# A new instruction order for one pipeline step on TensorE, ScalarE, VectorE, GpSimd and the DMA queue

## The diff under test

Each engine's list for one step is put in another order, and the loop is cut at another place, so that a call can belong to the step before or after. On TensorE, leaving the cut aside, five things differ: `feed_mean` comes ahead of `proj(1,1)`, `feed_var` ahead of `proj(1,2)`, `feed_w2` behind `proj(0,4)`, `proj(0,5)` ahead of the second `scores`, and with it the banks of j = 5 and the table `PJ_BEFORE`. ScalarE, VectorE and GpSimd get new lists too, and the sync engine renews the weight banks in the order 1, 2, 0, 3, 4, 5, 6, 7 where it was 4, 2, 6, 3, 0, 1, 5, 7. No call is added or dropped.

```diff
--- before.py
+++ after.py
@@ -851,9 +851,9 @@
         hid = sb("hid", [P, 3, T])
 
         PJ, SO, TP, FB = 0, (2, 4), 6, 7
-        PJ_BANK = ((0, 1, 0, 1, 0, 0, 1, 1), (0, 1, 0, 1, 1, 1, 0, 0))
-        PJ_BEFORE = {(0, 1): (0, 1, 4), (0, 2): (0, 0, 0), (0, 3): (0, 0, 1), (0, 4): (0, 0, 2), (1, 5): (0, 0, 3), (0, 5): (0, 0, 4), (0, 6): (0, 1, 5), (1, 0): (0, 0, 5), (1, 1): (0, 0, 6), (1, 2): (0, 1, 0), (1, 3): (0, 1, 1), (1, 6): (0, 1, 2), (0, 7): (0, 1, 3), (1, 7): (0, 1, 6), (1, 4): (1, 0, 7), (0, 0): (1, 1, 7)}
-        PJ_FIRST = (0, 0, 0, 0, 1, 1, 0, 0)
+        PJ_BANK = ((0, 1, 0, 1, 0, 1, 1, 1), (0, 1, 0, 1, 1, 0, 0, 0))
+        PJ_BEFORE = {(1, 1): (0, 0, 6), (1, 2): (0, 1, 0), (1, 3): (0, 1, 1), (1, 6): (0, 1, 2), (0, 7): (0, 1, 3), (1, 7): (0, 1, 6), (1, 4): (1, 0, 7), (0, 0): (1, 1, 7), (0, 1): (0, 1, 4), (0, 2): (0, 0, 0), (0, 3): (0, 0, 1), (0, 4): (0, 0, 2), (0, 5): (0, 0, 3), (1, 5): (0, 0, 4), (0, 6): (0, 0, 5), (1, 0): (0, 1, 5)}
+        PJ_FIRST = (0, 0, 0, 0, 1, 0, 0, 0)
         PJ_ENTRY = (1, 4)
 
 
@@ -987,15 +987,15 @@
                     with sp.Fori(2, 7) as i:
                         for t in range(TT):
                             copy_v(layer * B + i, t)
+                    renew(layer + 1, 1)
+                    renew(layer + 1, 2)
+                    renew(layer + 1, 0)
+                    renew(layer + 1, 3)
                     renew(layer + 1, 4)
-                    renew(layer + 1, 2)
+                    renew(layer + 1, 5)
                     renew(layer + 1, 6)
-                    renew(layer + 1, 3)
-                    renew(layer + 1, 0)
-                    renew(layer + 1, 1)
-                    renew(layer + 1, 5)
+                    renew(layer + 1, 7)
                     copy_v(layer * B + 7, 0)
-                    renew(layer + 1, 7)
                     copy_v(layer * B + 7, 1)
                     copy_v(layer * B + 8, 0)
                     copy_v(layer * B + 8, 1)
@@ -1082,18 +1082,18 @@
 
                 def step(m, s):
                     after, u, last = ((m, s + k) for k in (1, 0, -2))
-                    shift_lo(after)
-                    turn(u, 0, 0)
                     norms(u, 0)
                     normalise(u, 0, 0)
                     turn(u, 0, 1)
                     normalise(u, 0, 1)
                     feed_rstd(last)
+                    shift_lo(after)
                     turn(u, 1, 0)
                     norms(u, 1)
                     normalise(u, 1, 0)
                     turn(u, 1, 1)
                     normalise(u, 1, 1)
+                    turn(after, 0, 0)
 
                 pipeline_in_pairs(pool, step)
 
@@ -1234,36 +1234,36 @@
 
                 def step(m, s):
                     after, u, before, last = ((m, s + k) for k in (1, 0, -1, -2))
-                    feed_norm(last)
-                    sums(u, 1, 1)
-                    seed(u, 1)
                     rope(u, 1, 1, 1)
-                    soft_sum(before, 1)
+                    soft_scale(before, 1)
                     feed_hidden(last, 0)
-                    soft_scale(before, 1)
                     soft_top(u, 0)
                     soft_shift(u, 0)
+                    rope(after, 0, 0, 0)
                     feed_hidden(last, 1)
-                    rope(after, 0, 0, 0)
                     rope(after, 0, 0, 1)
                     sums(after, 0, 0)
                     feed_hidden(last, 2)
+                    rope(after, 0, 1, 0)
                     sums(after, 0, 1)
                     seed(after, 0)
-                    rope(after, 0, 1, 0)
                     rope(after, 0, 1, 1)
+                    soft_sum(u, 0)
                     feed_4(last)
-                    soft_sum(u, 0)
+                    soft_scale(u, 0)
                     soft_top(u, 1)
                     feed_1(before)
-                    soft_scale(u, 0)
                     soft_shift(u, 1)
+                    feed_2(before)
                     rope(after, 1, 0, 0)
-                    feed_2(before)
                     rope(after, 1, 0, 1)
                     feed_3(before)
                     sums(after, 1, 0)
                     rope(after, 1, 1, 0)
+                    sums(after, 1, 1)
+                    feed_norm(before)
+                    seed(after, 1)
+                    soft_sum(u, 1)
 
                 pipeline_in_pairs(dve, step)
 
@@ -1387,42 +1387,42 @@
 
                 def step(m, s):
                     after, u, before, last, oldest = ((m, s + k) for k in (1, 0, -1, -2, -3))
-                    copy_qkT(last, 1, 1, 0)
-                    copy_o(oldest, 1)
-                    copy_qkT(last, 1, 1, 1)
-                    exps(last, 0)
-                    copy_u(before, 0, 0)
-                    copy_u(before, 1, 1)
-                    feed_cols(oldest)
-                    copy_u(before, 0, 1)
-                    copy_u(before, 0, 2)
-                    square(before, 1, 0, 0)
-                    copy_qkT(before, 0, 0, 0)
-                    square(before, 1, 0, 1)
-                    copy_qkT(before, 0, 0, 1)
-                    square_x(oldest)
-                    copy_pT(last, 0)
-                    square(before, 1, 1, 0)
                     copy_qkT(before, 0, 1, 0)
-                    square(before, 1, 1, 1)
-                    exps(last, 1)
                     copy_o(last, 0)
                     copy_qkT(before, 0, 1, 1)
+                    copy_u(before, 1, 2)
                     gelu(oldest, 0)
-                    copy_u(before, 1, 2)
                     copy_u(before, 0, 3)
                     copy_u(before, 1, 3)
-                    shift_hi(after)
                     copy_u(u, 1, 0)
                     gelu(oldest, 1)
                     square(u, 0, 0, 0)
                     copy_qkT(before, 1, 0, 0)
                     square(u, 0, 0, 1)
+                    shift_hi(after)
+                    copy_pT(last, 1)
                     copy_qkT(before, 1, 0, 1)
-                    copy_pT(last, 1)
                     square(u, 0, 1, 0)
                     gelu(oldest, 2)
                     square(u, 0, 1, 1)
+                    copy_qkT(before, 1, 1, 0)
+                    exps(before, 0)
+                    copy_qkT(before, 1, 1, 1)
+                    copy_o(last, 1)
+                    copy_u(u, 0, 0)
+                    copy_u(u, 0, 1)
+                    copy_u(u, 1, 1)
+                    feed_cols(last)
+                    copy_u(u, 0, 2)
+                    square(u, 1, 0, 0)
+                    copy_qkT(u, 0, 0, 0)
+                    square_x(last)
+                    square(u, 1, 0, 1)
+                    copy_qkT(u, 0, 0, 1)
+                    copy_pT(before, 0)
+                    square(u, 1, 1, 0)
+                    exps(before, 1)
+                    square(u, 1, 1, 1)
 
                 pipeline_in_pairs(act, step)
 
@@ -1589,32 +1589,13 @@
                     last.then_inc(w2_p.sem, 1)
 
                 def step(m, s):
-                    after, u, before, last, oldest = ((m, s + k) for k in (1, 0, -1, -2, -3))
-                    transpose_qk(before, 1, 0, 0)
-                    proj(u, 0, 1)
-                    transpose_p(last, 1)
-                    transpose_qk(before, 1, 0, 1)
-                    proj(u, 0, 2)
-                    feed_w1(oldest, 2)
-                    proj(u, 0, 3)
-                    transpose_qk(before, 1, 1, 0)
-                    values(last, 1)
-                    transpose_qk(before, 1, 1, 1)
-                    feed_w2(oldest)
-                    proj(u, 0, 4)
-                    scores(before, 1)
-                    proj(u, 1, 5)
-                    transpose_o(last)
-                    proj(u, 0, 5)
-                    proj(u, 0, 6)
-                    proj(u, 1, 0)
-                    transpose_qk(u, 0, 0, 0)
+                    after, u, before, last = ((m, s + k) for k in (1, 0, -1, -2))
+                    feed_mean(last)
                     proj(u, 1, 1)
-                    feed_mean(last)
                     transpose_qk(u, 0, 0, 1)
                     transpose_p(before, 0)
+                    feed_var(last)
                     proj(u, 1, 2)
-                    feed_var(last)
                     transpose_qk(u, 0, 1, 0)
                     proj(u, 1, 3)
                     feed_turn(last)
@@ -1628,6 +1609,25 @@
                     feed_w1(last, 1)
                     proj(after, 1, 4)
                     proj(after, 0, 0)
+                    transpose_qk(u, 1, 0, 0)
+                    proj(after, 0, 1)
+                    transpose_p(before, 1)
+                    transpose_qk(u, 1, 0, 1)
+                    proj(after, 0, 2)
+                    feed_w1(last, 2)
+                    proj(after, 0, 3)
+                    transpose_qk(u, 1, 1, 0)
+                    values(before, 1)
+                    transpose_qk(u, 1, 1, 1)
```

(9 more changed lines are left out.)

## The computation

```python
for i in range(6):
    x = attn_layer(shift_tokens(x), Wqkv[i], q_scale[i], k_scale[i], Wo[i]) + x
    x = ffn_layer(shift_tokens(x), ln_g[i], ln_b[i], W1[i], b1[i], W2[i], b2[i]) + x

def attn_layer(x, Wqkv, qs, ksc, Wo):          # 16 heads of 64
    q, k, v = heads(x @ Wqkv)
    q, k = l2norm(q) * qs, l2norm(k) * ksc
    q = q * cos * scale + rotate_half(q) * sin * scale
    k = k * cos * inv + rotate_half(k) * sin * inv
    out = local_attention(q, k, v)             # window 32, looks one window back
    return merge(out) @ Wo

def ffn_layer(x, g, bln, W1, b1, W2, b2):
    xn = (x - mean(x)) / sqrt(var(x) + 1e-5) * g + bln
    a, gate = split(xn @ W1 + b1)
    return a * gelu(gate) @ W2 + b2
```

## The kernel as it stood

| what | value |
|---|---|
| median of three runs | 1834.82 us (1832.72 to 1835.04) |
| profiled execution: its own time, its span | 1836.63 us, 1834.7 us |
| TensorE matmul busy (weight load busy) | 1756.5 us, 96% (1363.9 us, 74%) |
| VectorE, ScalarE, GpSimd busy | 1562.6 us (85%), 1360.6 us (74%), 1316.7 us (72%) |
| mean granted TensorE clock | 0.98 |
| DMA | 264.08 MB, mean 144 GB/s |
| 1000 to 1200 us: TensorE, VectorE, ScalarE, GpSimd busy | 198.30, 184.94, 156.29, 155.26 us of 200 |

### Its profile

How to read it: one execution, slowest core, us unless ns; L and a number is a source line. 1 busy time by engine, 2 the same in 40 slices (tenths; PEclk the granted TensorE clock), 3 DMA queues, 4 the chain that set the end, 5 groups by cost and what they waited for, 6 DMA issues and landing times.

```text
span 1834.7 us, 57254 instructions
## 1 busy us (share of the span) xinstructions
PE 1756.5 (96%) x20416; PEld 1363.9 (74%) x20416; DVE 1562.6 (85%) x2309; ACT 1360.6 (74%) x2689; POOL 1316.7 (72%) x2011
## 2 busy tenths in 40 slices
PE   7989968999999999999999999999999999999986
PEld 5656645778777777777777777777777877777764
DVE  5756647899989999899999899998999998999973
ACT  6757746777877777777778777777777777777762
POOL 6543437878777877878787778777787877787750
PEclk9999989999999999999999999999999999999996
DMA  3576513656676564846466664648464666646461
GB/s 112 179 274 224 178 55 87 146 115 143 150 187 144 119 140 108 236 103 159 106 141 152 183 148 113 145 108 235 103 158 111 140 148 188 148 110 149 109 151 49
DMA packets 99750, 264.08 MB, mean 144 GB/s; under 512 B 26721, under 2 KB 34913, under 8 KB 99553
## 3 DMA queue, kind: packets, MB, share of 16 engines
q1 hardware_dynamic: 99552, 261.13, 56.3%
HBM read 45.02 MB, written 27.26 MB: 39 GB/s over the span
## 4 chain that ended last, share of the span: by engine, by line
PE 77%; issue 2%; DMA 2%; DVE 2%; POOL 1%; ACT 1%; SPq 1%; POOLq 0%; ACTq 0%; DVEq 0%
PE ps L1471 12%; PE ps L1488 10%; PE ps L1527 9%; PE ps L1473 9%; PE ps L1472 9%; PE ps L1506 9%; PE ps L1577 6%; PE ps L1516 4%; PE ps L1588 3%; DMA w_t<-weights_dram 2%; PE ps L1501 2%; PE ps L1554 1%; PE ps L1546 1%; PE ps L1563 1%; PE ps L1538 1%
## 5 line engine op out<-in xcount | busy, mean ns | idle before, releaser
L1145 DVE TENSOR_TENSOR rot<-ps,rope_l 128x1024 f32<-128x1024 f32 x384 | 464.0, 1219 | 53.6 <-ACT sq L1292 34.4
L1040 POOL TENSOR_TENSOR rot<-rot 128x512 f32<-128x512 f32 x384 | 485.7, 1287 | 14.6 <-DVE rot L1145 14.6
L1471 PE MATMUL ps<-w_t,xs_hi 128*128 128x512 f32 x768 | 376.4, 490 | 19.5 <-DVE rot L1145 8.8
L1081 POOL TENSOR_TENSOR rot<-rot,rnorm 128x1024 f32<-128x1024 f32 x192 | 365.9, 1906 | 16.3
L1302 ACT ACTIVATE un<-ps 128x512 f32<-128x512 f32 x384 | 229.4, 597 | 175.1 <-PE ps L1473 162.9
L1473 PE MATMUL ps<-w_t,xs_lo 128*128 128x512 f32 x768 | 305.1, 397 | 0.0
L1472 PE MATMUL ps<-w_t,xs_hi 128*128 128x512 f32 x768 | 303.8, 396 | 0.0
L1292 ACT ACTIVATE sq<-ps 128x512 f32<-128x512 f32 x384 | 230.6, 600 | 37.5 <-PE ps L1473 32.6
L1320 ACT ACTIVATE kT<-ps 64x512 f32<-64x512 f32 x384 | 226.7, 590 | 31.2 <-PE ps L1488 28.9
L1121 DVE TENSOR_REDUCE ssum<-sq 128x16 f32<-128x1024 f32 x192 | 232.5, 1211 | 13.6 <-ACT sq L1292 12.2
L1488 PE MATMUL ps<-ident_s,rot 128*128 128x128 f32 x1536 | 237.5, 277 | 6.3 <-POOL rot L1081 3.9
(11 more groups left out here) (120 smaller groups left out, 3117.6 us busy)
## 6 DMA issues: line engine op xcount, KB each, us to landing
vk<-un SPq DMA_DIRECT2D x1440, 128.0 KB, 2.3
w_t<-weights_dram SPq DMA_DIRECT2D x48, 512.0 KB, 5.8
weights_dram<-u_split SPq DMA_DIRECT2D x12, 1024.0 KB, 4.2
weights_dram<-qk_split SPq DMA_DIRECT2D x24, 512.0 KB, 5.1
raw<-wqk_dram SPq DMA_DIRECT2D x24, 256.0 KB, 5.3
wvt_s<-wvt_dram SPq DMA_DIRECT2D x12, 256.0 KB, 4.6
wo_s<-wo_dram SPq DMA_DIRECT2D x12, 256.0 KB, 5.5
w_s<-w_dram SPq DMA_DIRECT2D x6, 341.0 KB, 3.3
```

Of the source, the lines that this page charges most:

```text
L1040: last = G.tensor_tensor(cos[:, :, s, :], cos[:, :, s, :], sin[:, :, 1 - s, :], ALU.add)
L1081: G.tensor_tensor(v, v, rnorm[:, t, kind * H:(kind + 1) * H, None].broadcast_to([P, H, D]), ALU.mult).then_inc(nrm_g.sem, 1)
L1145: V.tensor_tensor(dst, src[:, None, :, :].broadcast_to([P, 2, H // 2, D]), tab[:, :, None, :].broadcast_to([P, 2, H // 2, D]), ALU.mult).t ...
L1471: M.matmul(bank, x_hi, w_t[:, j, 0, :], start=True, stop=False)
```

## Forecast, written ahead of the run

The prediction took TensorE to set the pace, 48 units of 31.34 us making about 1504 us. Its sum was 1835 - 14 (copy waits) + 5 (layer boundaries) = 1826 us; it forecast 1825 us, between 1807 and 1844.

## Measured

The kernel now needs 1.0% less time.

| | before | after |
|---|---|---|
| median of the timed runs | 1833.82 us (1832.72 to 1835.04, 4 runs) | 1815.10 us (1811.58 to 1818.67, 4 runs) |
| ratio, 95% interval | | 0.9897 [0.9883, 0.9911] |
| span of the profiled execution | 1834.7 us | 1814.8 us |

A forecast was written before the change was run, and what follows sets the result against it.

The forecast's parts named there:

- Step 1: Layer boundary: the wait for weights moves to bank 4, fifth in the queue, growing 1 us at each boundary, 5 us more.
- Step 2: TensorE's projections (0,6), (1,0): of 0.60 us waiting for ScalarE's copies, 0.3 us a step goes, 14 us less.
- Step 3: TensorE's step: earlier mean, variance and (0,5) each meet unready results, 0.3 us a step beyond the saving, about 1850 us.
- Step 4: Whole-kernel sum: 1835 us, 14 us less in the steps, 5 us more at the layer boundaries, net 1826 us.

## Looking back

### Why the prediction was wrong

It forecast 1825 us between 1807 and 1844, and 0.5% faster; the kernel took 1815.10 us and is 1.03% faster (ratio 0.9897 [0.9883, 0.9911]). Direction and range held. The size is about twice the forecast: 18.7 us, where 1825 us lies 8.8 us below the kernel before in the same comparison (1833.82 us) and 9.8 us below the 1834.82 us that the forecast started from. The forecast's sum was 14 us less in the steps and 5 us more at the layer boundaries; the traces show 6.0 us less in the plain steps, 7.3 us less at the boundaries and 6.6 us less at the two ends. So one term was more than twice too large, one had the wrong sign, and one was missing. That the total still lay in the range is luck: the first error hid a part of the other two.

**The main cause of the measured outcome** is in two parts. The first is the order of the weight reloads. The five steps with a layer boundary together fell from 165.5 to 158.1 us. With the new reload order alone the old kernel ran at 0.9965 of its time (6.2 us between the medians), and with the old reload order put back the new kernel took 1821.00 us instead of 1815.10. The second is a step that is 0.13 us shorter, 31.205 us instead of 31.334 in the 31 inner steps, and 0.22 us shorter in the nine plain steps nearer the ends: 6.0 us over the 40 plain steps. With the early mean and variance alone, and the VectorE and ScalarE calls that serve them, the old kernel ran at 0.9972 and its step fell by 0.11 us. The boundary steps and the plain steps account for about 13 of the 20 us between the traces. The two runs alone add up to less, 6.2 + 4.0 = 10.2 of the 18.7 us between the medians; which part of the new order brings the rest was not taken apart.

**Step 1: the boundary wait was to move to bank 4 and grow by 1 us, 5 us more over five boundaries. Wrong in sign.** This is the step that failed most: 7.3 us less instead of 5 us more. It was read from where a load stood in the queue and when it landed: bank 0 was fifth and landed 12 us after the first issue, so a fifth bank 4 would too. But the four loads of 512 KB ahead of it were only part of the reason. The third, bank 6, could not be issued before its last reader was done, 8.37 us behind the mean matmul, and the sync engine held banks 3, 0, 1 and 5 behind it though they were free. In the new order bank 6 stands seventh and holds back only bank 7. The fifth load landed 15.6 to 16.0 us behind the mean matmul in the old order and 13.3 to 14.8 us behind it in the new. At three boundaries that was in time (at one of them bank 4 landed at 1001.42 us and its projection started at 1001.74 us); at the other two projection (1,4) still waited 1.23 and 1.02 us, where the old order had waits of 1.7 to 2.1 us at every boundary. So the wait did move to bank 4, as forecast, but it shrank. How much of this is the stop that went, and how much that bank 0 moved from the fifth place to the third, no run separates. The row "7.10 us, x7" of the queue had hidden the stop of 3.6 us inside it. What would have shown it is the list of last readers: bank 6 is read after banks 0 to 3.

**Step 2: the waits of the last two projections of the row (1,5), (0,5), (0,6), (1,0) for ScalarE's copies were to fall by 0.3 us a step, 14 us less. The waits fell, the gain didn't stay.** Over 500 to 1750 us, about 40 steps, TensorE's weight load waited 21.8 us for the copies before and 8.3 us after, so 0.34 us a step did go. In exchange the scores waited longer for the copy of the transposed k: their idle grew from 0.36 to 0.53 us a step, as ScalarE now runs the exponential (1.28 us of table load and 1.03 us of work) between the two copies, and from feed_w2's start to the next projection it takes 0.09 us more. The stretch of the step from behind the second tile's last transposes of k to behind the next unit's first transposes of q was 8.11 us before and 8.08 us after: 0.03 us where the forecast had 0.3. All plain steps together gained 6.0 us instead of 14. What the move of projection (0,5) does alone in the old kernel, no run shows. The prediction looked at TensorE's list and at no other engine's.

The Trainium skill, "ScalarE activation tables: per-element evaluation and per-set limits", section "What a function is on this engine", puts one table load at 1283 ns between functions of different sets; the trace agrees with 1.28 us. The Trainium skill's page "TensorE: Matmul & The Clock Gate", section "Architectural detail: the array is 16× 32×32, not 1× 128×128", says that ScalarE and VectorE work off their queues strictly in order. The trace agrees: the exponential ends at 1043.89 us and the copy that the scores need starts at 1043.92.

**Step 3: the earlier mean and variance might run into results that aren't ready. This was the risk, and it is where the step got shorter.** They did not wait. In the kernel before, the variance (L1554) waited 0.25 us a step for the square and the transpose of the reciprocal root (L1563) 0.27 us, and neither wait is in the new step (500 to 1750 us of the kernel before):

```profile
PEld ps L1563 <- POOL rtok L1072: 10.6, 39, 0.3
...
PEld ps L1554 <- ACT xq L1377: 9.6, 39, 0.3
```

TensorE's stretch from the first of projection (1,1) and the mean to the values of tile 0 fell from 5.47 to 5.14 us. With mean and variance put back the new kernel took 1851.44 us, slower than the old one by 1.0%. What lets them start so early is ScalarE's exponential, now ahead of the second copy, which looked like a cost: with it put back behind that copy, the scores waited 0.2 us a step less, but VectorE idled 2.03 us a step ahead of its sum, the mean waited 1.07 us for the residual sum, and the kernel took 1881.44 us. And projection (0,5) fills the wait that the early exponential makes: with the projection put back behind the scores, their wait grew from 0.53 to 1.19 us and the kernel took 1855.93 us.

So the new lists of TensorE, ScalarE and VectorE hang together. Each of these three parts undone alone in the new kernel costs 36 to 66 us, while all 40 plain steps together gained 6.0: the large numbers price the mismatch with lists that were fitted to each other, not the gain. Yet the early mean and variance alone, put into the old kernel with the calls that serve them, brought 0.11 of the 0.13 us. GpSimd's new list and most of VectorE's were in no run put back.

**Step 4: the sum had terms only for the steps and the boundaries.** It left out the ends of the pipeline. From the first projection to the first mean the traces show 78.6 us before and 75.1 us after. Two more runs with the old fill order took 77.1 and 77.3 us, and one with the new order 75.1 us, so some 2 us of this belong to the order and the rest to the run. Another 1.8 us lie ahead of the first projection, in code that the change doesn't touch and that took from 256.3 to 259.5 us in eight traces, and 1.4 us in the drain, which varies by more than that from run to run (below). How much of these last terms the change earned stays open.

### What to carry to other kernels

Where the issuer of a queue waits for the last reader of a buffer, everything behind that entry waits too: put the reload of a buffer that comes free late behind the others, and read a late landing by its issue time as well as by its place. (The new order still has bank 4, which is needed first, in the fifth place, and two waits of about 1 us for it are left; an order that keeps bank 6 back and takes bank 4 first was not run.) In a software-pipelined step in which the engines are 78 to 99% busy, as here from 1000 to 1200 us, a wait that is removed on the busiest engine can be worth almost nothing, here 0.03 us of 0.34, so the list of the engine that released it is to be read as well. A part of such an order that looks like a pure cost (here an exponential ahead of a copy) can be what the rest needs, so it is tested by undoing it alone.

### What the runs showed of the hardware

A boundary wait can cost more than its own length. With the early mean and variance alone in the old kernel one wait for weights was 3.05 us long, and right behind it the granted TensorE clock was at the lower of its two levels (1.2 GHz instead of 2.4 GHz) for 3.4 us; that boundary step has 35.57 us, against 32.8 to 33.6 us for the others, whose waits were up to 2.35 us long. The windows of that run, and the loads behind the wait, with 0.43 us from one projection matmul's weights to the next instead of 0.23:

```profile
1004.00:1008.00 4.00, 3.35 (x18) 2.37 (x13) 3.95 (x5) 2.03 (x5) 3.61 (x7) 1.00 0.79 287
1008.00:1012.00 4.00, 2.04 (x6) 1.66 (x7) 0.48 (x1) 0.71 (x3) 3.92 (x4) 0.74 1.03 343
```

```profile
1006.72 0.19 PEld L1473 LDWEIGHTS ps<-w_t,xs_lo 128*128 128x128 f32 x1
1009.96 0.29 PEld L1471 LDWEIGHTS ps<-w_t,xs_hi 128*128 128x128 f32 x1 [3.05 <-DMA w_t<-weights_dram]
1010.12 0.34 PEld L1472 LDWEIGHTS ps<-w_t,xs_hi 128*128 128x128 f32 x1
1010.55 0.33 PEld L1473 LDWEIGHTS ps<-w_t,xs_lo 128*128 128x128 f32 x1
```

(Columns of the windows: stretch, length, busy us of PE, PEld, DVE, ACT and POOL, granted clock, DMA share, GB/s.) A wait of 2.19 us in the new kernel with the old reload order was followed by the same fall. One of 2.52 us in the same execution and one of 2.12 us in the kernel before were not, so the length of a wait alone doesn't tell.

The drain goes with the clock in the same way. From the 47th mean matmul to the end the changed kernel took 49.0 us, and the kernel that differs from it only in the reload order took 44.7 us. The granted clock from 1760 us on, where the pipeline runs empty, first of the changed kernel, then of the other one:

```profile
1760.00:1770.00 10.00, 5.79 (x83) 4.92 (x84) 6.99 (x11) 3.52 (x7) 0.70 (x1) 0.82 0.83 190
1770.00:1780.00 10.00, 8.35 (x83) 6.72 (x84) 4.41 (x7) 2.71 (x5) 0.00 (x0) 0.67 0.47 134
1780.00:1790.00 10.00, 6.69 (x82) 4.50 (x81) 2.72 (x6) 2.17 (x5) 0.00 (x0) 0.84 0.00 0
```

```profile
1770.00:1780.00 10.00, 6.77 (x147) 5.54 (x147) 7.04 (x11) 2.25 (x3) 0.70 (x1) 1.00 0.76 174
1780.00:1790.00 10.00, 7.51 (x90) 5.47 (x90) 3.63 (x8) 4.38 (x8) 0.00 (x0) 1.00 0.37 113
1790.00:1800.00 10.00, 4.74 (x14) 2.77 (x14) 2.85 (x8) 0.89 (x2) 0.69 (x1) 0.69 0.00 0
```

Differences of up to 4.3 us at the end of this kernel are thus no sign of the change.
